# Changed duration estimates in the build-time planner of a one-core fp32 decoder layer

### What is the reference?

```python
# 1: scan
x_in, z = split(rmsnorm(ln(x)) @ in_proj_w); x_in = silu(x_in)
a_mod = sigmoid(x_in @ A_proj_w + A_proj_b)
h = a_t[:, :, None] * a_base * h + b_t[:, None, :] * x_t[:, :, None]
y_t = einsum('bdn,bn->bd', h, c_t)
x = x + ln(x) + ((y + D * x_in) * silu(z)) @ out_proj_w
# 2: cross-attention on ctx_1024; 3: causal self-attention, then
logits = h2 @ Wr + br                      # two of eight experts count
mid = gelu(einsum('bsd,edf->bsef', h2, e_w1) + e_b1)
eo = einsum('bsef,efd->bsed', mid, e_w2) + e_b2
moe = einsum('bse,bsed->bsd', w, eo)
```

### What was edited?

Numbers of the planner are changed, and two calls are added that put a table load of 1.3 us on its ScalarE clock after `m_in` and after `m_z`. The planned time to empty `m_in` and `m_z` goes from 1.0 to 2.4 us, and 1.3 us more pass on ScalarE's clock behind each. On VectorE `m_U` goes from 1.4 to 1.8 us, `m_y` from 0.7 to 0.85 (and its second part likewise), `m_scan` from 2.9 to 3.1 and `m_H` from 1.75 to 1.9. The Exp of a second-pass item goes from 0.18 to 0.1 us plus its columns. No instruction is added, removed or resized.

```diff
--- before.py
+++ after.py
@@ -54,13 +54,13 @@
 SCAN_LENGTH, ATTENTION_LENGTH, MIXTURE_LENGTH, SHARE = 235.0, 651.0, 300.0, 0.6
 PAIRS = ("m_in", "m_z", "m_A", "m_rep", "m_zT", "m_U", "m_J", "x_turn", "s_turn", "r_turn", "neg_rows", "e_bias", "back")
 HOP, EARLY, FETCHED, STORED, LEAD, NEVER = 0.15, 0.3, 4.0, 3.2, 1.25, 1e9
-LANDED, ALL_LANDED = 8.0, 26.0
+LANDED, ALL_LANDED, TABLE = 8.0, 26.0, 1.3
 PE_US = {"m_turn": 0.9, "m_in": 3.4, "m_z": 3.4, "m_bc": 1.7, "m_A": 6.8, "m_rep": 0.9, "m_G": 0.4, "m_zT": 1.7,
          "m_U": 1.7, "m_J": 1.7, "m_y": 2.0, "m_out": 3.4, "x_turn": 1.7, "s_turn": 1.7, "r_turn": 1.7, "x_ctx": 0.5,
          "split": 1.7, "values": 1.3, "neg_rows": 0.5, "sums": 1.7, "spread": 0.6, "o_proj": 0.9, "logits": 1.6,
          "w_turn": 0.5, "e_bias": 1.7, "up": 1.35, "down": 1.35, "back": 1.7}
-OUT_US = {"m_turn": 0.9, "m_in": 1.0, "m_z": 1.0, "m_bc": 0.4, "m_A": 1.9, "m_rep": 2.5, "m_G": 0.6, "m_zT": 1.0,
-          "m_U": 1.4, "m_J": 1.0, "m_y": 0.7, "m_out": 0.7, "x_turn": 1.2, "s_turn": 1.6, "r_turn": 1.6, "x_ctx": 0.4,
+OUT_US = {"m_turn": 0.9, "m_in": 2.4, "m_z": 2.4, "m_bc": 0.4, "m_A": 1.9, "m_rep": 2.5, "m_G": 0.6, "m_zT": 1.0,
+          "m_U": 1.8, "m_J": 1.0, "m_y": 0.85, "m_out": 0.7, "x_turn": 1.2, "s_turn": 1.6, "r_turn": 1.6, "x_ctx": 0.4,
           "split": 0.7, "values": 0.4, "neg_rows": 1.0, "sums": 0.3, "spread": 0.75, "o_proj": 0.75, "logits": 0.2, "w_turn": 0.7, "e_bias": 1.2, "back": 1.2}
 
 
@@ -215,6 +215,7 @@
         done = yield from self.through("act", "m_turn", b, q)
         yield 1, done
         done = yield from self.through("act", "m_in", b, q)
+        self.clock.run("act", TABLE)
         yield 4, done
         yield from self.through("act", "m_bc", b, q)
         yield 2, 0.0
@@ -243,14 +245,14 @@
             weights = self.work("pool", 2.3, "m_W", b, q, p)
             done = yield from self.through("dve", "m_U", b, q, p)
             yield 2.5, done
-            done = self.work("dve", 2.9, "m_scan", b, q, p, after=weights)
+            done = self.work("dve", 3.1, "m_scan", b, q, p, after=weights)
             yield 2.5, done
-            done = self.work("dve", 1.75, "m_H", b, q, p)
+            done = self.work("dve", 1.9, "m_H", b, q, p)
             yield 1.5, done
             done = yield from self.through("act", "m_J", b, q, p)
             yield 2.5, done
             yield from self.through("dve", "m_y", b, q, p)
-            done = self.clock.run("dve", 0.7)
+            done = self.clock.run("dve", 0.85)
             yield 2, 0.0
         yield from self.through("dve", "m_out", b, q, after=done)
         yield 2, 0.0
@@ -322,7 +324,7 @@
                 at = ("second", b, s, n, i, j)
                 self.add(*at)
                 self.fill(1, (QW - a) / 2400 + 0.06, *at)
-                ready = self.evict("act", 0.18 + (QW - a) / 1250, *at)
+                ready = self.evict("act", 0.1 + (QW - a) / 1250, *at)
                 yield (QW - a) / 500, 0.0
             if behind is not None:
                 yield 0.0, laid
```

### What did one profiled run look like?

One profiled execution on the slowest core, in us unless ns is written; L12 is line 12 of the kernel. 1 busy time (PEld: TensorE's weight loads), 2 busy tenths in 40 slices (PEclk: granted clock), 3 DMA queues, 4 the chain that ended last, 5 costly groups with the idle time before them and its releaser, 6 DMA issues.

```text
span 3726.1 us, 45496 instructions
## 1 busy us (share of the span) xinstructions
PE 3341.0 (90%) x17537; PEld 2351.4 (63%) x17537; DVE 2109.4 (57%) x4050; ACT 1367.2 (37%) x2406; POOL 770.1 (21%) x633
## 2 busy tenths in 40 slices
PE   5768888899997998899999799889999979889998
PEld 4645544578874555468887455446888745447887
DVE  6555665647654557544765455755566544644554
ACT  1123444433322533443332243453333244453332
POOL 1013021123222130112223112001223313002331
PEclk9878888999997898889999789888999979899999
DMA  2011111011121120101111212001111122101211
GB/s 74 1 32 53 38 43 37 12 54 57 46 60 55 47 64 27 37 24 54 54 51 52 67 39 68 25 26 35 49 57 52 57 66 69 51 25 54 60 57 45
DMA packets 127433, 174.52 MB, mean 47 GB/s; under 512 B 20244, under 2 KB 90022, under 8 KB 127206
## 3 DMA queue, kind: packets, MB, share of 16 engines
q1 hardware_dynamic: 127218, 171.62, 15.8%
HBM read 147.42 MB, written 24.15 MB: 46 GB/s over the span
## 4 chain that ended last, share of the span: by engine, by line
PE 70%; DVE 8%; ACT 4%; issue 2%; DMA 1%; SPq 1%; POOL 0%; DVEq 0%; ACTq 0%; POOLq 0%
PE PS L1327 19%; PE PS L1341 18%; PE PS L981 6%; PE PS L1243 5%; PE PS L1221 3%; PE PS L1191 3%; DVE mx L1838 3%; PE PS L1274 2%; PE PS L1102 1%; ACT pt L1464 1%; PE PS L1206 1%; PE PS L1255 1%; PE PS L1088 1%; PE PS L1064 1%; ACT qs L1452 1%
## 5 line engine op out<-in xcount | busy, mean ns | idle before, releaser
L1341 PE MATMUL PS<-mid,w 128*128 128x512 f32 x3072 | 784.7, 392 | 0.0
L1496 ACT ACTIVATE mid_in<-PS,eb 128x512 f32<-128x512 f32 x512 | 353.2, 690 | 1005.5 <-PE PS L1327 1005.5
L1341 PEld LDWEIGHTS PS<-mid,w 128*128 128x128 f32 x3072 | 581.6, 189 | 123.0
L1838 DVE TENSOR_REDUCE mx<-PS 128x2 f32<-128x308 f32 (+7 forms) x704 | 460.3, 703 | 278.5 <-PE PS L1195 176.7
L1464 ACT ACTIVATE pt<-PS 128x512 f32<-128x512 f32 (+4 forms) x1024 | 458.2, 524 | 350.0 <-PE PS L1221 196.6
L1985 DVE CAST mid<-mid_in 128x512 fp32r<-128x512 f32 x512 | 231.3, 452 | 577.2 <-ACT mid_in L1496 576.5
L1191 PE MATMUL PS<-keys,qs 96*128 96x154 bf16 (+4 forms) x1280 | 302.6, 340 | 148.5 <-DVE mx L1838 65.5
L1987 DVE TENSOR_TENSOR mid<-mid_in,mid 128x512 fp32r<-128x512 f32 x512 | 382.3, 747 | 17.6
L1221 PE MATMUL PS<-qs,keys 99*128 99x512 bf16 (+4 forms) x1024 | 305.8, 365 | 51.6 <-ACT pt L1464 32.3
L2114 POOL TENSOR_TENSOR w<-w_in,w 128x512 fp32r<-128x512 f32 x128 | 213.8, 1672 | 502.0 <-ACT w L1488 502.0
L1191 PEld LDWEIGHTS PS<-keys,qs 96*128 96x128 bf16 x1280 | 110.5, 109 | 315.1 <-DVE mx L1838 125.3
(11 more groups left out here) (250 smaller groups left out, 4987.4 us busy)
## 6 DMA issues: line engine op xcount, KB each, us to landing
w_in<-in_L_ffn_e_w SPq DMA_DIRECT2D x128, 256.0 KB, 2.8
w1a_in<-in_L_ffn_e_w SPq DMA_DIRECT2D x64, 256.0 KB, 2.7
w1b_in<-in_L_ffn_e_w SPq DMA_DIRECT2D x64, 256.0 KB, 3.1
keys<-k_store SPq DMA_DIRECT2D x48, 192.0 KB, 3.2
raw<-w_store SPq DMA_DIRECT2D x32, 256.0 KB, 3.6
oT<-w_store SPq DMA_DIRECT2D x32, 256.0 KB, 3.6
xq_store<-parts SPq DMA_DIRECT2D x16, 384.0 KB, 2.4
qs<-xq_store SPq DMA_DIRECT2D x32, 192.0 KB, 3.3
```

Of the source, the lines that this page charges most:

```text
L1341: m = nc.tensor.matmul(banks(use)[:, k * BANK:(k + 1) * BANK], w2[:, f, a, k * P:(k + 1) * P], mid[:, n % (LAG + 1), bb, :], start=(f == 0 ...
L1496: nc.scalar.activation(mid_in[:, n % (LAG + 1), BANK:], PS[:, 6 + n % 2, :], ACT.Gelu, bias=eb1[:, e, f:f + 1]).then_inc(gelu_made, 1)
L1838: nc.vector.tensor_reduce(mx[:, unit(b, s, n) % 2, t, j0:j0 + per], src, AX.X, ALU.max).then_inc(evicted["dve"], 1)
```

### How long did it take before?

| what | before |
|---|---|
| median of 3 runs | 3723.5 us (3711.93 to 3735.8) |
| profiled execution | 3727.39 us, span 3726.1 us |
| TensorE (PE) busy | 3341.0 us, 90% |
| VectorE (DVE) busy | 2109.4 us, 57% |
| ScalarE (ACT) busy | 1367.2 us, 37% |
| GpSimd (POOL) busy | 770.1 us, 21% |
| mean granted TensorE clock | 0.907 |
| share of TensorE in the chain that ended last | 70% |

### Did it help?

Run time went down by 1.2%.

The kernel after takes 3678.6 us (median of 4 runs, 3675.64 to 3684.77) beside 3721.5 us before (median of 4 runs, one more than in the table ahead of the prediction). The ratio is 0.9881, 95% interval 0.9859 to 0.9902: 1.2% faster, where 0.2% was forecast and 3692 us was the lower end of the range. The profiled execution took 3684.77 us.

What follows compares the result with a forecast made beforehand. TensorE was taken to bound the kernel, with gains only in gaps of attention with scan: 17 us saved less 10 lost, net some 7 us (0.2%). Predicted 3717 us, 3692 to 3748 in 8 of 10 cases.

Steps and rivals of the forecast that it cites:

- The sum itself: Whole kernel: 17 us of scan waits saved, 10 us of attention waits lost, net some 7 us or 0.2% faster.
- That TensorE bounds the kernel and the pure mixture can win nothing: Pure mixture: TensorE busy 180.00 of 180.00 us at clock 1.00, so order wins nothing; attention with scan: 158.83 of 186.00.
- That the corrections are right in direction, as emptying `m_in` takes 2.3 us with its table load: ScalarE evictions of m_in: 1.03 us behind a 1.28 us load in 13 of 16 cases; old plan had 1.0.
- That table loads on ScalarE are off the path: Loads sit on ScalarE, 37% busy, and TensorE's waits for it are short; no saving was counted for them.
- That a third of the 51 us of waits for the scan's tiles J and F would go, 17 us,: TensorE's scan waits, 34.6 us for J and 16.9 for F: better placing saves a third, 17 us.
- That the 98 us of waits for row maxima and Exp would grow by a tenth: Attention: TensorE waits 65.5 us for first-pass maxima, 32.3 for second-pass Exp; items pulled forward lose 10 us.
- A scatter of 20 us either way: Whole kernel: spread of about 20 us around the net, since a greedy order changes in many places at once.
- The slower end of 3755 us: Scan left unfinished at mixture's end or first-pass items bunched behind VectorE: 98 us of waits grow by half, 49 us.

### Why was the prediction wrong?

The main cause of the outcome: the new order of the same instructions leaves TensorE less time at 1.2 GHz. That time is 607 us in the mean of the runs after and 696 us before; at 0.42 us lost for each, 37 of the 47 us between the means are clock, and about 9 are waits and other time at full clock. In the pair of profiles, 27 of 43 us are matmuls that ran faster and 15 are waits. No part of the change does it alone: with only the table loads counted the kernel gained 19 us, nearly all of it waits, with only VectorE's scan items lengthened 10 us, nearly all of it clock, and with only the Exp estimate shortened it lost 31 us, though that same edit gains 19 us on top of the other two.

- **The sum itself** is the step that failed most: it had waits alone, 17 us won and 10 us lost. The clock of 0.88 in the attention stood in the row that the prediction quoted, and wasn't priced. Before, 696 us of the span ran at 1.2 GHz, worth 290 us at 0.42. The change took 89 us of them away, worth 37 us, which is five times the net of 7 us that was forecast.
- **That TensorE bounds the kernel and the pure mixture can win nothing** held. A stretch of mixture is busy 180.00 of 180.00 us before and after, and the mixture of the first batch element takes 429 to 437 us whichever order stood in it.
- **That the corrections are right in direction, as emptying `m_in` takes 2.3 us with its table load** failed for this item. In the trace of the kernel before, ScalarE made each of the 13 loads ahead of `m_in` early and then still waited 1.7 us or more for the bank to be filled; emptying it took 1.03 us, as the old plan had it (1.0). The new 2.4 us is further from the chip, and the kernel gained 19 us with it all the same.
- **That table loads on ScalarE are off the path** held for the loads, for the same reason. But the estimates of them are what changes the order, and with those alone the part of the span that isn't clock fell by 17.5 us.
- **That a third of the 51 us of waits for the scan's tiles J and F would go, 17 us,** failed. These waits were 51.5 us before and 49.3 after.
- **That the 98 us of waits for row maxima and Exp would grow by a tenth** failed in its sign. They fell from 97.8 to 68.7 us. Much of this moved to neighbouring rows: waits for maxima before second-pass scores went from 1.6 to 10.1 us, and idle time before first-pass scores with no releaser shown from 45.7 to 56.5. Over all releasers TensorE's idle time fell by 15 us; the forecast's net was 7.
- **A scatter of 20 us either way** was too small as a measure of what a reordering does. The subsets of this one change went from 31 us slower to 43 us faster. The slower end of 3755 us, given for a bad order, is where the Exp estimate alone ended (3756.8 us). That agreement is luck: the forecast got there by 49 us more of waits, and the loss was about half clock (14 of 29 us between the means).

What stays open: why these orders hold the clock up. Where it was found, in the third and fourth eighth of the attention of batch element 1, it went with 5 us less of idle time in 120 us. But the table loads alone had 19.6 us less idle time in their profile than before (365.5 against 385.1) and won only 2 us by the clock in the mean of 10 runs, so the amount of idle time doesn't settle it. An order changed at that place alone, to tell the placing of the gaps from their sum, was not tried.

Open too is whether the new numbers had to be nearer the chip for this, or whether any reordering scatters the time so. That the order sets it is shown: with the new order for element 0 alone the gain of the first stretch came again (14 us in the mean of both profiles), and with it from element 1 on that of the attention of element 1 (8 us). But no order was tried that came from changes with no relation to the chip, so the rival that this order was a lucky draw stands.

That the planner's own clock ended 47 us earlier and the chip 47 us too reads as a coincidence: it doesn't know the granted clock, which gave four fifths of the measured gain, and for the table loads alone it ended 42 us earlier where 19 were measured, for the Exp estimate alone 19 us earlier where the chip was 31 us slower.

### What carries over to other kernels?

For a kernel whose TensorE is busy 90% of the span but at a mean clock of 0.91, write down the time at 1.2 GHz beside the idle time before a reordering is priced: here it was 696 us against 385. Estimates in a greedy planner are not knobs with a sign. The Exp of 512 columns was planned at 0.59 us and is now at 0.51, and the trace of the kernel before has five of them in 2.56 us; making this number truer cost 31 us alone and gained 19 us in company. A table load counted where the trace shows it ahead of the wait gained 19 us. So judge a set of estimates together, on the chip, and read an item's time from when its bank is full. And before a difference of one stretch between two profiles is explained, look at a stretch whose order didn't change: here such stretches differed by up to 8 us.

### What did the runs show of the hardware?

- The low clock comes in stretches in which TensorE looks busy. Between 360 and 420 us it was busy 54.7 us of 60 with the table loads counted alone, and yet the granted clock was 0.67. Over 350 to 430 us of that kernel, no group of TensorE's waits has one above 1.4 us:

```profile
PE PS L1193 <- DVE mx L1840: 2.2, 6, 0.9
PE PS L1208 <- ACT qs L1454: 1.8, 3, 1.1
PE PS L1223 <- ACT pt L1466: 1.4, 1, 1.4
```

  The fall itself, in slices of 5 us:

```profile
355.00:360.00 5.00, 3.46 (x13) 1.22 (x11) 2.35 (x4) 3.81 (x7) 3.00 (x5) 1.00 0.22 79
360.00:365.00 5.00, 4.83 (x16) 1.80 (x14) 0.48 (x1) 2.19 (x5) 1.03 (x1) 0.54 0.22 79
365.00:370.00 5.00, 5.00 (x11) 2.85 (x10) 0.00 (x0) 0.88 (x4) 0.00 (x0) 0.50 0.00 0
```

  The clock stayed at 0.50 up to 380 us with TensorE busy throughout, and the longest wait in the 15 us ahead of its fall was 2.0 us.

  The Trainium skill, in "TensorE: Matmul & The Clock Gate", section "HAM oscillation — how this bites in real kernels", tells of single long idle gaps as what drops the clock. In this stretch the trace shows the low clock with short gaps alone, 5.3 us of them in 60.
- Executions of one and the same kernel follow the same price: over 36 runs of the kernel before, the span spread from 3706 to 3748 us with 0.43 us per us at 1.2 GHz, and with the clock taken out the standard deviation is 2.1 us in place of 9.6.
- The ScalarE load of an activation table (1283 ns) is made ahead of the wait for the operand: at all 25 loads ahead of `m_in` and `m_z` in the kernel before, ScalarE waited 1.6 us or more between the load and the instruction that uses it.
